# A selective-state scan inside a fused kernel: decays and states kept in PSUM, C multiplied channel-major, products summed by GpSimd

**Trace summary.** The page is one execution under the profiler, slowest core; times in us unless marked ns, Lnnn a source line. Parts: engine busy times, 40 slices in busy tenths (PEclk is TensorE's granted clock), DMA queues, the critical chain, the costliest instruction groups (busy, mean ns, idle before and its releaser), DMA issues. The chain is left out here.

```text
span 1588.5 us, 19021 instructions
## 1 busy us (share of the span) xinstructions
PE 1187.6 (75%) x6829; PEld 819.3 (52%) x6829; DVE 1201.5 (76%) x2052; ACT 712.5 (45%) x1448; POOL 462.4 (29%) x323
## 2 busy tenths in 40 slices
PE   3643775667778887888788786788787887778977
PEld 2333453434556555655566454655565454555745
DVE  6999559995799748995799549995899558984223
ACT  3774453214644355444643355434643454433232
POOL 0342023320254204441354104440354114531111
PEclk7755786768888998899889998999889998989999
DMA  9311102220000000100000000100000000000000
GB/s 348 117 58 37 40 12 86 58 71 0 1 28 1 1 14 1 53 1 1 0 28 1 1 15 1 54 1 1 0 28 1 0 1 27 1 1 1 1 0 27
DMA packets 20422, 44.45 MB, mean 28 GB/s; under 512 B 2090, under 2 KB 3626, under 8 KB 20324
## 3 DMA queue, kind: packets, MB, share of 16 engines
q1 hardware_dynamic: 20324, 43.18, 8.3%
HBM read 38.98 MB, written 4.19 MB: 27 GB/s over the span
## 5 line engine op out<-in xcount | busy, mean ns | idle before, releaser
L1283 POOL TENSOR_TENSOR dBu<-du,bsb 128x1024 f32<-128x1024 f32 x128 | 310.6, 2428 | 263.2 <-DVE h L1098 186.9
L1289 POOL TENSOR_TENSOR arena<-arena 128x256 f16<-128x256 f32 (+1 forms) x176 | 134.1, 762 | 811.0 <-ACT arena L718 810.5
L472 PE MATMUL HT<-ident,h 128*128 128x128 f32 x1024 | 181.7, 327 | 223.4 <-DVE acc L913 206.8
L472 PEld LDWEIGHTS HT<-ident,h 128*128 128x128 f32 x1024 | 138.8, 167 | 268.5 <-DVE h L1098 233.8
L710 ACT ACTIVATE dA<-delta,negA 128x256 f32<-128x256 f32 x512 | 217.9, 497 | 114.4 <-DVE h L1098 113.9
L1098 DVE TENSOR_TENSOR_SCAN h<-dA,carry,dBu 128x256 f32<-128x256 f32 x256 | 215.3, 900 | 0.6 <-POOL dBu L1283 0.6
L1098 DVE TENSOR_TENSOR_SCAN h<-dA,dBu 128x256 f32<-128x256 f32 x256 | 204.9, 858 | 0.0
L1118 DVE SCALAR_TENSOR_TENSOR arena<-arena,GU 128x256 f32<-128x256 f32 (+1 forms) x176 | 72.7, 413 | 161.8 <-ACT arena L843 161.8
L913 DVE SCALAR_TENSOR_TENSOR acc<-HT,ct,acc 128x512 f32<-128x512 f32 x256 | 177.8, 733 | 1.4 <-PE HT L472 1.1
L843 ACT ACTIVATE arena<-GU,ghalf 128x256 f32<-128x256 f32 x88 | 41.7, 474 | 264.3 <-PE GU L651 264.3
L649 PE MATMUL GU<-tT,wg_sb 128*128 128x256 f16 x352 | 104.4, 297 | 0.7 <-DVE tT L955 0.7
(11 more groups left out here) (218 smaller groups left out, 2386.8 us busy)
## 6 DMA issues: line engine op xcount, KB each, us to landing
zst<-in_x SPq DMA_DIRECT2D x4, 1024.0 KB, 5.5
x<-in_x SPq DMA_DIRECT2D x8, 512.0 KB, 3.7
out_dram<-x SPq DMA_DIRECT2D x8, 512.0 KB, 2.8
wd_sb<-in_wd SPq DMA_DIRECT2D x1, 2560.0 KB, 24.1
arena<-in_w2T SPq DMA_DIRECT2D x10, 256.0 KB, 3.0
wg_sb<-in_wg SPq DMA_DIRECT2D x1, 2112.0 KB, 11.8
wu_sb<-in_wu SPq DMA_DIRECT2D x1, 2112.0 KB, 17.6
ctx_sb<-in_ctxT SPq DMA_DIRECT2D x4, 512.0 KB, 4.9
```

What stands on the lines that cost most here:

```text
L472: last = nc.tensor.transpose(HT[t][:, e * P:(e + 1) * P], h[n % 2][:, e, t * P:(t + 1) * P], ident[:, :])
L1283: nc.gpsimd.tensor_tensor(dBu[n % 2][:, :, :], du[:, :, :], b, ALU.mult).then_inc(dbu_ready, 1)
L1289: nc.gpsimd.tensor_tensor(pl[c % 3][0:m, :], pb[c % 3][0:m, :], ph[c % 3][0:m, :], ALU.subtract)\
```

**Timings so far.**

| | value |
|---|---|
| time, median of 3 | 1596.1 us |
| span of the profiled execution | 1588.5 us |
| busy: PE / DVE / ACT / POOL | 1187.6 / 1201.5 / 712.5 / 462.4 us |
| state transposes (L472, PE) x1024 | 181.7 us busy |
| scans (L1098, DVE) x512 | 420.2 us busy, mean 900 ns with a carry, 858 ns without |
| scans from 600 to 900 us, median | 721 ns with a carry, 659 ns without |
| sums of states (L913, DVE) x256 | 177.8 us busy, mean 733 ns |
| decays (L710, ACT) x512 | 217.9 us busy, mean 497 ns |
| dBu (L1283, POOL) x128 | 310.6 us busy, mean 2428 ns |
| two slots' scans, first to last start | 619.1 to 704.5 us, 785.4 to 874.0 us |
| normalisation of z (L1072, DVE), one slot | 2.91 us for four instructions |

**Task.**

```python
u = silu(conv(in_proj(ctx)))                 # 512 channels e, 512 tokens
x_dbl = einsum('ke,bel->bkl', x_proj_w, u)   # dt_lo, B (16 rows), C (16 rows)
delta = softplus(dt_proj(dt_lo) + dt_proj_b); A = -exp(A_log)
def step(state, xs):                         # 16 states n for each channel e
    d_t, B_t, C_t, u_t = xs
    dA = jnp.exp(d_t[..., None] * A)
    state = state * dA + (d_t * u_t)[..., None] * B_t[:, None, :]
    y_t = jnp.einsum('ben,bn->be', state, C_t)
    return (state, y_t)
y = (y + D * u) * silu(z)                    # z = layernorm(x)
x = x + y
x = x + ffn(layernorm(x)); x = x + attention(layernorm(x), ctx); x = x + ternary_ffn(layernorm(x))
```

**Change tried.** Two PSUM banks, once the target of the transposes, hold the decays: bank b has the channel blocks 2b and 2b+1. The scan writes the states over the decays in place. VectorE multiplies them with the row of C, broadcast over the partitions (`bcs` carries a row of B and a row of C for each state, in three buffers), into `hc`, and GpSimd adds `hc` to `acc`, which is channel-major now. The transposes of all states are gone; the finished sum, times the gate, is transposed once a slot (`y0`, `y1`). The carries are copied by ScalarE, z is normalised by ScalarE, and D*u comes from ScalarE in place of TensorE. The order strings follow; one of the new ones is shown (before, `ff:c` stood behind the same states).

```diff
+        d0 d1 bdt hmid:0 l1g:0 l1:0 l1g:1 l1:1 hmid:1 dl0 l1g:2 l1:2 l1d:0 l1g:3 dl1 l1:3 l1d:1 l1g:4 sp:0 l1:4
+        l1d:2 sp:1 l1g:5 l1:5 l1d:3 sp:2 l1g:6 l1:6 l1d:4 l1g:7 l1:7 l1d:5 acc0 hmid:2 l1g:8 l1:8 nstart bc0 zn
+        l1d:6 l1g:9 h0 bc1 n:0 l1:9 l1d:7 h1 bc2 n:1 l1g:10 l1:10 bc3 n:2 l1d:8 l1x:10 l1d:9 bc4 n:3 z l1d:10
+        l1end ffg:0 x1load bc5 n:4 ff:0 ffg:1 bc6 n:5 gate ff:1 ffg:2 ff:2 ffd:0 bc7 n:6 ffg:3 bc8 n:7 ff:3
+        ffd:1 bc9 n:8 ffg:4 ff:4 ffd:2 ffg:5 bc10 n:9 ff:5 bc11 n:10 ffd:3 ffg:6 ff:6 bc12 n:11 ffd:4 ffg:7 bc13
+        n:12 ff:7 ffd:5 bc14 n:13 ffg:8 ff:8 ffd:6 ffg:9 bc15 n:14 ff:9 ffd:7 n:15 ffg:10 nend head:0 ff:10
+        ffd:8 ffx:10 y0 y1 head:1 ffd:9 ffd:10 >xp0 >xp1 ffend a0 a1 c0 c1 >conv:0 >conv:1 xattn x3 >score >attn
+        >u""",
 
...
-        dA = [sb(f"dA{i}", [P, KD, T]) for i in range(2)]
         dBu = [sb(f"dBu{i}", [P, KD, T]) for i in range(2)]
-        h = [sb(f"h{i}", [P, KD, T]) for i in range(2)]
-        bsb = [sb(f"bsb{i}", [P, 2, T]) for i in range(2)]
-        acc = sb("acc", [P, NT, DI])
+        hc = [sb(f"hc{i}", [P, KD, T]) for i in range(2)]
+        bcs = [sb(f"bcs{i}", [P, 2, T]) for i in range(3)]
+        acc = sb("acc", [P, KD, T])
+        gz = sb("gz", [P, KD, T])
         carry = sb("carry", [P, KD, DS])
...
+        DA = [psum("DA0"), psum("DA1")]
+        dA = [bank[:, :].rearrange("p (c n) -> p c n", c=2) for bank in DA]
...
-                    def states_by_token(s, n):
-
-                        k = s * DS + n
-                        pe.wait_ge(scan_done, k + 1)
-                        for t in range(NT):
-                            if k:
-
-                                pe.wait_ge(ht_used, NT * (k - 1) + t + 1)
-                            for e in range(KD):
-                                last = nc.tensor.transpose(HT[t][:, e * P:(e + 1) * P],
-                                                           h[n % 2][:, e, t * P:(t + 1) * P], ident[:, :])
-                            last.then_inc(ht_ready, 1)
-
...
-                    def decays(s, n):
+                    def keep_state(n, b):
+                        nc.scalar.activation(carry[:, 2 * b:2 * b + 2, n:n + 1], dA[b][:, :, T - 1:T], ACT.Copy)\
+                            .then_inc(carried, 1)
+
+                    def decays(slot, s, n):
                         k = s * DS + n
-                        if k >= 2:
-                            act.wait_ge(scan_done, k - 1)
                         if n == 0:
                             act.wait_ge(delta_ready, s + 1)
-                        for e in range(KD):
-                            last = nc.scalar.activation(dA[n % 2][:, e, :], delta[:, e, :], ACT.Exp,
-                                                        scale=negA[:, e * DS + n:e * DS + n + 1])
-                        last.then_inc(dA_ready, 1)
+                        for b in range(2):
+                            if k:
+                                act.wait_ge(hc_ready, 2 * (k - 1) + b + 1)
+                            if n and slot.ssm[0] == 0:
+                                keep_state(n - 1, b)
+                                act.wait_ge(carried, kept(s, n - 1, b))
+                            for j in range(2):
+                                e = 2 * b + j
+                                last = nc.scalar.activation(dA[b][:, j, :], delta[:, e, :], ACT.Exp,
+                                                            scale=negA[:, e * DS + n:e * DS + n + 1])
+                            last.then_inc(dA_ready, 1)
 
...
+                        elif kind == "z":
+                            half, b = slot.ssm
+                            if before(i, "zn"):
+                                act.wait_ge(zn_ready, before(i, "zn"))
+                            if (slot, "t3") in rnd:
+                                act.wait_ge(misc_ready, rnd[slot, "t3"] + 1)
+                            for c in range(KD):
+                                nc.scalar.activation(gz[:, c, :], zst[:, c, half * T:(half + 1) * T], ACT.Tanh,
+                                                     scale=zrs2[:, c:c + 1], bias=zshift2[:, c:c + 1]).then_inc(act_step, 1)
+                                steps += 1
+                            act.wait_ge(act_step, steps)
+                            for c in range(KD):
+                                part = zst[:, c, half * T:(half + 1) * T]
+                                last = nc.scalar.activation(part, part, ACT.Identity, scale=zrs[:, c:c + 1],
+                                                            bias=zshift[:, c:c + 1])
+                            last.then_inc(tz_ready, 1)
+                        elif kind[:2] == "bc":
...
-                    def add_state(s, n):
-                        for t in range(NT):
-                            k = NT * (s * DS + n) + t
-                            dve.wait_ge(ht_ready, k + 1)
-                            if n:
-                                dve.wait_ge(ht_used, k + 1 - NT)
-                            nc.vector.scalar_tensor_tensor(acc[:, t, :], HT[t][:, :], ct[:, t, n:n + 1], acc[:, t, :],
-                                                           ALU.mult, ALU.add).then_inc(ht_used, 1)
-
-                    def keep_state(s, n):
...
-                            ins.then_inc(zn_ready, 1)
-                        elif kind in ("z0", "z1"):
-                            t = int(kind[1])
-                            dve.wait_ge(tz_ready, NT * s + t + 1)
-
-                            nc.vector.scalar_tensor_tensor(a[:, t, :], a[:, t, :], 1.0, M[:, :], ALU.add, ALU.mult)\
-                                .then_inc(misc_free[bank], 1)
...
+                        elif kind == "gate":
+                            half = slot.ssm[0]
+                            dve.wait_ge(tz_ready, s + 1)
+                            nc.vector.scalar_tensor_tensor(gz[:, :, :], gz[:, :, :], 1.0, zst[:, :, half * T:(half + 1) * T],
...
                         elif kind == "n":
                             k = s * DS + n
-                            if n == 0:
...
+                            if n == 1:
+                                dve.wait_ge(acc0_ready, s + 1)
+                            if n == 0 and slot.ssm[0] == 1 and s:
+                                dve.wait_ge(carried, kept(s, DS - 1, 1))
+                            for b in range(2):
+                                dve.wait_ge(dA_ready, 2 * k + b + 1)
+                                if b == 0:
+                                    dve.wait_ge(dbu_ready, k + 1)
+                                for j in range(2):
+                                    e = 2 * b + j
+                                    first = carry[:, e, n:n + 1] if slot.ssm[0] else 0.0
+                                    nc.vector.tensor_tensor_scan(dA[b][:, j, :], dA[b][:, j, :], dBu[n % 2][:, e, :], first,
+                                                                 ALU.mult, ALU.add).then_inc(scan_done, 1)
+                                if b == 0:
+                                    round_read(dve, slot, f"bc{n}")
+                                    if k >= 2:
+                                        dve.wait_ge(acc_done, k - 1)
+                                dve.wait_ge(scan_done, KD * k + 2 * b + 2)
+                                c_row = bcs[k % 3][:, 1:2, :].broadcast_to([P, 2, T])
+                                nc.vector.tensor_tensor(hc[n % 2][:, 2 * b:2 * b + 2, :], dA[b], c_row, ALU.mult)\
+                                    .then_inc(hc_ready, 1)
                         elif kind in ("l1", "ff"):
                             c = chunk[slot, kind, n]
                             m = HCH[n] if kind == "l1" else P
...
                         elif (kind, n) == ("head", 0):
 
-                            k = NT * (s * DS + DS)
-                            dve.wait_ge(ht_used, k)
-                            round_read(dve, slot, "z1")
-                            step(nc.vector.tensor_tensor(acc[:, :, :], acc[:, :, :], a[:, :, :], ALU.mult))
-                            settle()
+                            dve.wait_ge(acc_done, DS * (s + 1))
+                            dve.wait_ge(gate_ready, s + 1)
+                            nc.vector.tensor_tensor(acc[:, :, :], acc[:, :, :], gz[:, :, :], ALU.mult).then_inc(y_ready, 1)
+                        elif kind in ("y0", "y1"):
+
+                            arrived(slot, kind)
+                            t = int(kind[1])
...
                         nc.gpsimd.tensor_tensor(dBu[n % 2][:, :, :], du[:, :, :], b, ALU.mult).then_inc(dbu_ready, 1)
+
+                    def add_state(s, n):
+                        k = s * DS + n
+                        pool.wait_ge(hc_ready, 2 * k + 2)
+                        if n == 0:
+                            pool.wait_ge(acc0_ready, s + 1)
+                        else:
+                            pool.wait_ge(acc_done, k)
```

(124 more changed lines are left out.)

134 lines of the change are left out of this document (51 added, 83 removed).

**Forecast.** VectorE was taken to bound the scan stretches. Terms 120 + 15 + 45 + 15 + 24 - 97 - 23 - 9 gave +90 us, taken as +65: 1661 us, range 1585 to 1725; chance of slower 0.72.

**Effect.** The edit cost 4.6% of the run time.

The changed kernel took 1670.8 us (median of 4 runs, 1665.3 to 1673.0) against 1596.6 us for the kernel before (median of 4 runs, one more than stand behind the 1596.1 us above): 1.0465 times as long, 95% interval 1.0442 to 1.0488. The profiled execution spans 1671.2 us, 82.7 us more than the 1588.5 us of before.

What follows compares the result with a forecast made beforehand.

Steps and rivals of the forecast that it cites:

- VectorE bounds the scan stretches, and the removed transposes pay nothing: Scan stretches of eight slots: VectorE is the limit, busy 49.49 of 50 us; removed TensorE work pays almost nothing.
- Scans held up by GpSimd: 512 scans, averaging 900 ns against medians of 659 and 721: about 97 us excess should go with dA in PSUM.
- Idle time behind the tanh: After a state's last product, VectorE idles for two exponentials and a tanh: 79 chunks x 1.5 = 120 us lost.
- Conversions in the first slot: First slot: VectorE idles behind the weight conversions, some 15 us lost.
- VectorE's waits for its own scans and PSUM access: At the states, VectorE waits for its own scans and PSUM access: estimated 128 x 0.35 = 45 us lost.
- GpSimd slower than VectorE in states without a chunk: States without a chunk: GpSimd's two operations take 4.7 us, more than VectorE's 4.2; 15 us lost.
- The slot ends: Each slot's end adds GpSimd's last sum and the y transposes, about 3 us, 24 us lost in all.
- Normalisation of z and carry copies: Both leave VectorE: z's normalisation gains 2.9 us a slot, 23 us in all; the carry copies gain 9 us.
- The 25 us taken off the sum of 90: Whole kernel: some idle time hides in work that waits today anyway, so +90 us was taken as +65.
- The way to a faster kernel: ScalarE slips the tanh into VectorE's slack, leaving only gains and small losses: about 1560 us; chance of any faster outcome 0.22.

**Why the time came out where the forecast had it.**

The forecast was 1661 us and slower; measured was 1670.8. A slot here is the work on one half sequence, a chunk a piece of a feed-forward block that stands between two states, and a scan stretch runs from the first to the last scan start of a slot.

The main cause of the loss is the one that the forecast named: the decays went from two whole buffers in SBUF to one in PSUM, so ScalarE can make the next decays only after VectorE's last product of a state, and the tanh of the following chunk, and in the first slot the weight conversion, stand behind them in ScalarE's order. Inside the stretches VectorE's idle time ahead of the chunks' products rose from 11.9 to 92.6 us, and ahead of all conversions from 1.6 to 36.0 us. With the tanh alone put ahead of the decays the changed kernel fell from 1670.8 to 1614.8 us, and with the conversions ahead as well to 1603.5 us, nothing left out. Holding the decays back in the kernel of before, with GpSimd and PSUM as they were, cost 123.6 us, though 53.7 us of that are scans held up longer by GpSimd, which the changed kernel does not have. Step by step:

- **VectorE bounds the scan stretches, and the removed transposes pay nothing.** This fits the trace. VectorE was idle for 15.7 of 736.0 us of the stretches before. TensorE's busy time fell by 106.2 us (1187.6 to 1081.4), yet the stretches took 823.3 us in sum instead of 735.9. No run took out the transposes alone.
- **Scans held up by GpSimd, 97 us to gain.** The mechanism was right, and the size nearly so. (The forecast calls 900 ns the mean of the scans; that is the half with a carry, the other half has 858, and the 97 us come out of both.) Before, 101 of the 512 scans took over 0.8 us, every one of them beside a GpSimd instruction, up to 2.78 us. After, none took more than 0.76 us, though 447 of them overlap one by more than 0.05 us. The scans' busy time fell by 79.5 us (420.2 to 340.7). About 10 us of the gap to 97 are the PSUM operands: the medians rose from 659 and 722 ns to 680 and 740. Most of the rest is that the records of neighbouring scans overlap: by their own lengths the fall is 85.8 us. The Trainium skill, "GPSIMD Engine Reference", section "Specifications", says that GpSimd's SBUF interfaces are shared with VectorE and contended by VectorE instructions in a 2-port mode or with two SBUF inputs. By that rule the scan with one input in PSUM should run free, and here the trace agrees, with the 0.76 us.
- **What still reads two SBUF tensors.** The forecast left this out. GpSimd's busy time rose from 462.4 to 749.6 us, and the gate's product, now of two SBUF tensors, took 2778 ns on average; with a quarter of GpSimd's sum it took 1216 ns. The ternary thresholds of the second slot took 66.0 us instead of 58.1, worked out as the sum of their groups. Together about 20 us. The thresholds are half of what the second slot's stretch lost (118.7 to 129.3 us); a wait of 3.0 us for a weight transfer is in it too.
- **Idle time behind the tanh, 79 waits of 1.5 us, 120 us.** The mechanism and the single wait were right; the number of waits was too large. The stretches hold 77 chunks, and 60 of them waited, 1.54 us on average and 92.6 us in all. The 17 others did not wait: 6 follow another chunk and not a state, 6 stand behind the long product of the gate, and 5 stand behind the ternary thresholds. Before the change 11 chunks had waited, 11.9 us, so the term is 80.7 us.
- **Conversions in the first slot, 15 us.** Too small: their waits rose by 34.4 us, and the first stretch from 90.1 to 119.5 us. Each conversion waits on ScalarE for two decays and then for its own pass over up to 1408 columns.
- **VectorE's waits for its own scans and PSUM access, 45 us.** An estimate, too large: the idle time ahead of the products with C was 25.8 us, 5.1 of it for GpSimd, and the PSUM operands cost about 10 us, so some 31.
- **GpSimd slower than VectorE in states without a chunk, 15 us.** About right: VectorE waited 8.3 us for dBu and 5.1 for the sum. Leaving three quarters of the sum out of the changed kernel saved 30.9 us, leaving them out once ScalarE's order was mended 72.4 us. GpSimd is the second limit, and as the changed kernel stands it is mostly hidden behind the first.
- **The slot ends, 24 us.** Close: 14.7 us of waiting for the last sum and 5.9 for the transposes of y, and a product with a median of 1.67 us that took 1.23 before.
- **Normalisation of z and carry copies, 23 and 9 us to gain.** Right in kind, too small: they had been 28.5 and 16.3 us of VectorE's time.
- **The 25 us taken off the sum of 90 for idle time that hides in waits of today.** Borne out by 11.9 us only, the waits for the tanh that the stretches had before. The rest is luck: the tanh was put 40 us too high, the waits for its own scans 14 too high, and the gain from z and the carries 13 too low; against that the conversions were 19 too low, the scans' gain some 7 too high, and the 20 us of slowed instructions were missing. The terms as measured add up to about 68 us, the spans differ by 82.7, and some 15 us belong to no term. So the total of the forecast is nearer than its terms.
- **The way to a faster kernel, 1560 us with the tanh in VectorE's slack.** Put to the test, the tanh ahead of the decays gave 1614.8 us. The forecast of that case left GpSimd out: its two passes and a chunk's difference, 2.35 + 2.35 + 0.67 us, take 5.4 us a state, and over 26 us of the kernel with tanh and conversions ahead it was busy 26.00.

The gain was thus given back twice: first to a buffer that is no longer double, and behind that to an engine with two passes a state instead of one. The Trainium skill, "GPSIMD Engine Reference", section "When to use GPSIMD", counts GpSimd about two times slower than VectorE for elementwise work with two inputs. This trace agrees: GpSimd's product of 1024 columns takes 2.35 us where VectorE's of two SBUF tensors takes 1.23.

**What to carry to other kernels.**

When two buffers become one, look at what stands behind the refill in the refilling engine's order: here a 0.45 us tanh that depended on none of it cost 56 us until it was put ahead. Work taken from a busy engine should be priced on the one that gets it, at its own speed: a saving on VectorE of 79.5 us in the scans met a GpSimd that now needs 5.4 us for a state with a chunk. And what leaving work out saves can be small only because another limit covers it: three quarters of GpSimd's sum were worth 30.9 us in the changed kernel and 72.4 us once ScalarE's order no longer held VectorE up.

**What was not expected of the hardware.**

A VectorE instruction of two SBUF tensors that meets a GpSimd one was held for up to nearly that one's whole length: a scan of 0.66 us took up to 2.78 us where the dBu products take 2.36 us, and the 341-column threshold of 0.58 us was recorded with 2.62 us. How long it is held is a matter of timing: in the kernel of before, making the decays later, with no work added, lengthened the scans' busy time by 53.7 us. Fewer scans met a GpSimd instruction then (80 of 512 took over 0.8 us, against 101), but 55 instead of 19 took over 2.5 us.

The mean granted clock of TensorE over the execution fell from 0.865 to 0.803 of full speed (of 2.4 GHz) when the transposes left and TensorE stood idle more. No cost of it can be seen where VectorE waits on TensorE's results outside the scan stretches: the waits for the tanh behind TensorE's products were 149.8 us before and 149.6 after, those of the sum into x that follows the attention's last product 41.2 and 39.5. No run isolated the clock.
